# Row maxima in the FFN steps, each behind one half of an up or down product

## The edit

TensorE's order in a step j of 6 to 11 was: gate; units 0 and 1; up; units 2 and 3; first half of down; units 4 and 5; second half of down. It becomes: gate; unit 0; first half of up; unit 1; second half of up; unit 2; the waits of the down product; unit 3; first half of down; unit 4; second half of down; unit 5. VectorE's order stays: units 0 and 1, the hidden product, units 2 to 5.

```diff
     part = lead[EARLY * (j - EARLY_FROM):EARLY * (j - EARLY_FROM + 1)] if j >= EARLY_FROM else []
-    return part[:2], part[2:]
+    return part
...
-                    for s in early[j][0]:
+                    for s in early[j][:2]:
                         spare_step(s)
...
-                    for s in early[j][1]:
+                    for s in early[j][2:]:
                         spare_step(s)
...
                     for k in range(KD):
-                        for s in between[2 * k:2 * k + 2] if k < KD - 1 else between[2 * k:]:
+                        for s in between[k:k + 1]:
                             spare_step(s)
                         ins = three(ps_acc[:, k, :], fdown, hd, lambda a, _: a[:, m, k * P:(k + 1) * P],
                                     lambda a, _: a[:, j % 2, :], [0], first=(m == 0), last=(m == FM - 1),
                                     without="a" if whole else None)
                     ins.then_inc(fd_ps.sem, 1)
+                    for s in between[KD:]:
+                        spare_step(s)
...
-                    for s in early[j][0]:
+                    for s in early[j][:1]:
                         spare_step(s)
...
-                    three(ps_main[:, 2 + j % 2, :], fup, xnT, w_of, x_of, range(KD),
-                          without="a" if whole else None).then_inc(fu_ps.sem, 1)
+                    for k in range(KD):
+                        for s in early[j][1:2] if k else []:
+                            spare_step(s)
+                        ins = three(ps_main[:, 2 + j % 2, :], fup, xnT, w_of, x_of, [k], first=(k == 0),
+                                    last=(k == KD - 1), without="a" if whole else None)
+                    ins.then_inc(fu_ps.sem, 1)
...
                     if j:
-                        down(j - 1, early[j][1])
+                        for s in early[j][2:3]:
+                            spare_step(s)
+                        down(j - 1, early[j][3:])
```

More of the change, by code:

```diff
@@ L200, in build @@
     early = [early_steps(plan, j) for j in range(CHUNKS * FM)]
-    late = plan[sum(len(a) + len(b) for a, b in early):-1]
+    late = plan[sum(len(e) for e in early):-1]
     last_turn = plan[-1]
@@ L724, in ones_below_k @@
                     ready = sum(s[0] == "max" and s[3] == len(units[s[2]]) - 1 for j in range(TILES)
-                                for s in early[j][0] + early[j][1])
+                                for s in early[j])
                     if ready:
@@ L744, in body @@
                                             ALU.subtract).then_inc(flo_done.sem, 1)
-                    for s in early[j][0] + early[j][1]:
+                    for s in early[j]:
                         max_parts(s)
```

## The program it belongs to

```python
xn = layernorm(x)
s = attn_moe(xn, ...)                       # 16 heads of 16, 4 KV heads, causal; 8 experts, top 2
g = silu((silu(xn @ gate_w.T * gate_s) * (xn @ up_w.T * up_s)) @ down_w.T * down_s)   # 704 hidden
return x + s * g
# in attn_moe: softmax(where(causal, q @ k.T / 4, -inf)) @ v, then the output product and the experts
```

## Where the time went without the edit

| | us |
|---|---|
| median of 3 runs | 1174.63 (1173.91 to 1176.61) |
| the profiled execution | 1175.91 |
| its span | 1174.2 |
| PE busy | 1051.0 (90%) |
| DVE busy | 824.9 (70%) |
| ACT busy | 582.7 (50%) |
| POOL busy | 373.5 (32%) |
| chain that ended last | PE 60%, DVE 22% |

### Its profile

The page is one execution under the profiler, slowest core; times in us unless marked ns, Lnnn a source line. Parts: engine busy times, 40 slices in busy tenths (PEclk is TensorE's granted clock), DMA queues, the critical chain, the costliest instruction groups (busy, mean ns, idle before and its releaser), DMA issues.

```text
span 1174.2 us, 18673 instructions
## 1 busy us (share of the span) xinstructions
PE 1051.0 (90%) x6624; PEld 631.6 (54%) x6624; DVE 824.9 (70%) x2036; ACT 582.7 (50%) x905; POOL 373.5 (32%) x696
## 2 busy tenths in 40 slices
PE   1588999999998999899998999999999889999997
PEld 1465343368875434337886533335888543333786
DVE  6668888455676888835767788855577688883565
ACT  4453665644353465572335266564335346657242
POOL 6234422132443331223434332212254233112342
PEclk9999999999999999999999999999999999999999
DMA  7275000000119000000025600000011910000002
GB/s 197 67 81 56 2 3 1 20 19 1 57 62 120 9 2 2 1 20 18 18 90 67 70 2 2 2 19 19 1 54 54 116 22 2 2 1 20 19 19 72
DMA packets 49920, 41.30 MB, mean 35 GB/s; under 512 B 9825, under 2 KB 49313, under 8 KB 49825
## 3 DMA queue, kind: packets, MB, share of 16 engines
q1 hardware_dynamic: 49824, 40.08, 19.1%
HBM read 19.74 MB, written 4.19 MB: 20 GB/s over the span
## 4 chain that ended last, share of the span: by engine, by line
PE 60%; DVE 22%; issue 5%; ACT 5%; DMA 3%; SPq 3%; POOL 2%; DVEq 0%; ACTq 0%
PE ps_main L1304 18%; PE ps_acc L1304 10%; PE ps_acc L1564 8%; PE ps_spare L1366 8%; PE ps_main L1538 6%; DVE ps_spare L1078 5%; DVE mxa L1081 5%; PE ps_spare L1304 3%; ACT pexp L910 3%; DMA qs<-qkT 2%; DVE sgf L1124 2%; PE ps_spare L1388 1%; SPq L584 1%; PE ps_spare L1598 1%; SPq L586 1%
## 5 line engine op out<-in xcount | busy, mean ns | idle before, releaser
L910 ACT ACTIVATE pexp<-ps_main 128x1024 f32<-128x1024 f32 (+3 forms) x384 | 293.3, 809 | 172.9 <-PE ps_main L1538 170.6
L1366 PE MATMUL ps_spare<-ks,qs 96*128 96x512 bf16 (+3 forms) x768 | 223.9, 331 | 41.1 <-DVE mxa L1081 12.0
L1081 DVE TENSOR_REDUCE mxa<-ps_spare 128x1 f32<-128x512 f32 (+2 forms) x304 | 198.6, 686 | 56.1 <-PE ps_spare L1370 27.2
L756 POOL TENSOR_SCALAR_AFFINE_SELECT pexp<-pexp 128x256 f32<-128x256 f32 x256 | 103.0, 410 | 355.9 <-ACT pexp L910 353.9
L1366 PEld LDWEIGHTS ps_spare<-ks,qs 96*128 96x128 bf16 x768 | 70.8, 97 | 221.1 <-DVE mxa L1081 77.0
L1538 PE MATMUL ps_main<-qs,ks 99*128 99x512 bf16 (+3 forms) x768 | 175.4, 327 | 5.0 <-ACT pexp L910 4.6
L1078 DVE CUSTOM_DVE_ANT_0 ps_spare<-ps_spare,causal 128x384 f32<-128x384 f32 (+1 forms) x256 | 156.3, 641 | 22.0 <-PE ps_spare L1366 20.5
L1564 PE MATMUL ps_acc<-pexp,vt 128*32 128x512 f32 (+3 forms) x1536 | 163.3, 498 | 1.0 <-POOL pexp L756 0.8
L764 POOL TENSOR_TENSOR gu_lo<-sgm,gu_hi 128x512 fp32r<-128x512 f32 x64 | 83.0, 1297 | 202.2 <-ACT gu_hi L929 202.2
L929 ACT ACTIVATE gu_hi<-sgm 128x512 fp32r<-128x512 f32 x64 | 40.5, 632 | 167.2 <-DVE sgm L1285 167.2
L1538 PEld LDWEIGHTS ps_main<-qs,ks 99*128 99x128 bf16 x768 | 65.6, 98 | 69.9 <-ACT pexp L910 33.7
(11 more groups left out here) (220 smaller groups left out, 2126.4 us busy)
## 6 DMA issues: line engine op xcount, KB each, us to landing
xr<-in_L_attn_x_dram SPq DMA_DIRECT2D x100, 128.0 KB, 2.2
qs<-qkT SPq DMA_DIRECT2D x96, 128.0 KB, 7.9
out_dram<-x SPq DMA_DIRECT2D x16, 256.0 KB, 2.3
ks<-qkT SPq DMA_DIRECT2D x48, 64.0 KB, 6.5
stage_w<-in_L_attn_w_dram SPq DMA_DIRECT2D x4, 512.0 KB, 4.9
stage_w<-in_L_attn_w_dram SPq DMA_DIRECT2D x1, 1024.0 KB, 5.8
stage_w<-in_L_ffn_gate_w_dram SPq DMA_DIRECT2D x1, 704.0 KB, 6.0
stage_w<-in_L_ffn_up_w_dram SPq DMA_DIRECT2D x1, 704.0 KB, 7.4
```

The lines of the kernel that those rows point to most:

```text
L756: nc.gpsimd.affine_select(out=v, in_=v, compare_op=ALU.is_ge, fill=0.0, base=0, pattern=[[0, 2], [1, P]], channel_multiplier=-1)\
L910: nc.scalar.activation(pexp[:, n % 4, :, 0:w], ps_main[:, 2 * pr:2 * pr + 2, 0:w], ACT.Exp, scale=SCALE).then_inc(exp_done.sem, 1)
L1081: last = nc.vector.reduce_max(dst, ps_spare[:, bank_of(s), 0:nj * kn].rearrange("p (j n) -> p j n", j=nj), AX_X)
L1366: ins = nc.tensor.matmul(o, qs[0:SROWS, c, g * GH + j, (qt - c * CT) * P:(qt - c * CT + 1) * P], ks[0:SROWS, g, k0:k0 + kn], start=True, s ...
```

## Measured

New time over old: 0.9983, so close to no change.

| | before | after |
|---|---|---|
| median of 20 runs, us | 1175.61 (1173.77 to 1177.12) | 1173.2 (1171.82 to 1175.02) |
| ratio, 95% interval | | 0.9983 (0.9976 to 0.999) |
| span of the profiled execution, us | 1174.2 | 1172.6 |
| PE busy, us | 1051.0 | 1052.3 |
| DVE busy, us | 824.9 | 828.4 |

The change gains 0.17% of the time, 2.0 us of 1175.61 by the ratio: more than its uncertainty, and small. The median of before was 1174.63 us from three runs and is 1175.61 us from twenty; the ratio compares like with like.

A forecast was written before the change was run, and what follows sets the result against it. TensorE was taken as nearly always at work, losing time to VectorE's bank reads. Gains of 0.3 x 2 + 0.1 + 0.1, about 0.8 us a batch, 3 us in all, took 1174.63 to 1171.7 us, range 1168.8 to 1175.4.

The forecast's parts named there:

- The covered wait: Steps 7 and 9, TensorE before the sixth maximum: half a down product covers some 0.4 us of standing; net about 0.3 us.
- The later hidden product: VectorE reaches the second maximum, then the hidden product, 0.1 to 0.2 us later; the fifth maximum waits that much longer.
- The steps with a short turn: Steps 8 and 10, short row turn in fourth place: only 0.18 us is waited, net gain nil, within 0.1 us.
- Steps 6, 7, 9 and 11: Gains per batch: about 0.1 us in step 6, 0.3 in 7 and in 9, at most 0.1 in 11.
- The sum: Steps 6 to 11 of each batch: about 0.8 us gained a batch, 3 us in all four.
- The case given the best chance: Whole kernel faster by over 0.2%, chance 0.55.
- the middle case: Whole kernel within 0.2% of the time before, chance 0.33.
- The other side: Later hidden product costs 0.2 us in all 24 steps: about 3 us more, 1177.8 us; slower by over 0.2%: chance 0.12.

## Afterwards

### Why the prediction was nearly right, and what its size missed

The main cause of the outcome, a gain of 0.17%, is a difference of two effects. Putting the sixth row maximum behind the second half of the down product gained, and putting the second one into the middle of the up product lost. Each was measured alone: with the down part alone the kernel took 1169.04 us against 1175.8 (ratio 0.9941), with the up part alone 1179.89 us (ratio 1.0035). Their sum, -0.59% and +0.35%, is -0.24%; the whole change has -0.17% with an interval of -0.24 to -0.10%. In the traces they add up more closely still: over the stretch of steps 6 to 11 of the second batch the down part takes off 1.55 us, the up part puts on 0.93 us, and the whole change takes off 0.63 us.

- *The covered wait.* The forecast said that TensorE stood some 0.4 us longer than needed ahead of the sixth maximum in steps 7 and 9, whose bank VectorE had not yet read, and that half a down product fits in there. Right: with the sixth maximum moved in steps 7 and 9 alone, those steps shrank by 0.41 and 0.47 us, the others by nothing, and the kernel took 1171.35 us against 1175.8. The wait shown in the profile was only 0.26 us; the distance between the start of the fifth maximum's product and of the sixth's, 0.64 us, less the 0.23 us that lie between two starts of 512-column matmuls in a row, was the true one: 0.41 us.
- *The later hidden product.* The forecast said 0.1 to 0.2 us a step. Right: with the up part alone every one of the six steps grew by 0.14 to 0.17 us. VectorE works in a fixed order: second maximum, hidden product, third maximum. The second now arrives half an up product later, VectorE begins to read it 0.23 us later, the hidden product begins 0.18 us later (2.17 us from the gate product instead of 1.99), and the fifth maximum, which needs the bank of the third, starts 0.17 us later. TensorE's own time for the up product grew by 0.03 us only.
- *The steps with a short turn.* The forecast netted steps 8 and 10 at nil within 0.1 us. Measured, they lost 0.09 and 0.06 us: inside that bound, but this is where most of the shortfall of the sum lies. The forecast set the 0.18 us waited in step 8 against the loss of 0.1 to 0.2 us. That wait stands ahead of the fifth maximum, though, and with the down part alone it is still there (0.19 us); what the down part covers is the sixth's, about 0.09 us, and it gained 0.08 and 0.07 us in the two steps, while the up part took 0.15 in each. The sixth waits so little there because VectorE reads the short turn ahead of it in 0.41 us, a masked maximum of 512 columns in about 0.7.
- *Steps 6, 7, 9 and 11.* Forecast 0.1, 0.3, 0.3 and 0.1 us gained; measured 0.18, 0.24, 0.30 and 0.06. The 0.1 us of step 6 had no working behind it. That step 11 gains little because its closing down product needs the low half of the hidden product was right: in the changed kernel GpSimd ends that half at 393.54 us and the product starts at 393.60, 0.23 us behind the start of the last matmul of the sixth maximum (393.37), where in step 7 the next product follows such a matmul by 0.02 us.
- *The sum.* 0.8 us a batch was forecast, 0.63 to 0.72 measured in the four batches: 3 us, or 3.2 without rounding, against 2.7 in the traces, 2.0 by the ratio. That it came so near is in part luck: step 6 gave 0.08 us more than forecast, which made up half of what steps 8 and 10 lost. The time of 1173.2 us lies in the range of 1168.8 to 1175.4 us and 1.5 us above the forecast 1171.7. A full microsecond of that is the starting point, the median of before being 1175.61 us from twenty runs and 1174.63 from three. The case given the best chance, faster by over 0.2%, was missed narrowly at 0.17%, with 0.2% inside the interval: with an expected gain of 0.25%, so near the bound, its chance and that of the middle case should have been nearer each other.
- *The other side.* The rival was that the later hidden product costs 0.2 us in every step, with steps 7 and 9 gaining nothing on balance and the other four losing, and 1177.8 us in all. Part of it came: the loss is there in all six steps, and steps 8 and 10 do lose. But steps 6, 7, 9 and 11 won it back.

That the hidden product's place on VectorE is what hands on the delay is read from the traces; a kernel that lets VectorE read the third unit ahead of it was not tried.

### What to carry to other kernels

In this kernel, a unit that had to wait for a bank was best put behind independent work, and one whose result another engine needs in order was best put early. Both were "spread out" by the same change, and they moved the time in opposite ways by 0.59% and 0.35%. So cost each move of a reordering for itself: what the mover was waiting for, and what stands behind it on the engine that reads it. Where neighbouring records overlap, read the stall as the distance between starts less the work, not as the idle time printed.

### What was not expected

Small changes of order add up nearly exactly here: the step lengths of the whole change differ from the sum of its two halves by at most 0.02 us in a step and by 0.01 us over the six (-0.63 against -1.55 + 0.93 = -0.62). And the stretch repeats from batch to batch within 0.01 us in the kernel before, while the start, which none of the edits touches, varies by about 2 us over the five traces, one of each kernel (first unit at 81.39, 83.21, 81.24, 82.72 and 81.74 us). A gain of 2 us is therefore seen in single traces by the stretch that was changed, and in whole times only over many runs.
